# Two slots at a time in TensorE's attention loop on the even cores

**Trace summary.** One profiled execution on the slowest core, in us unless ns is written; L12 is line 12 of the kernel. 1 busy time (PEld: TensorE's weight loads), 2 busy tenths in 40 slices (PEclk: granted clock), 3 DMA queues, 4 the chain that ended last, 5 costly groups with the idle time before them and its releaser, 6 DMA issues. The chain is left out here.

```text
span 2886.6 us, 47619 instructions; the slowest of 8 cores (2831.2 to 2886.6 us)
## 1 busy us (share of the span) xinstructions
PE 2534.0 (88%) x15356; PEld 1334.5 (46%) x15442; DVE 1392.6 (48%) x2681; ACT 1237.3 (43%) x1903; POOL 418.4 (14%) x518
## 2 busy tenths in 40 slices
PE   6899989698853499959999999989995999999996
PEld 2433434234531266634555555446662555555542
DVE  1433322123118577757634443357775753444367
ACT  1546756687743278764111111127775411111143
POOL 3000000000004201044201110210114420111022
PEclk9999999899986699989999999999997999999998
DMA  9222030400115600022012220210004016422013
GB/s 151 53 66 73 19 84 12 93 25 26 51 51 160 180 12 13 9 40 49 4 30 34 45 37 1 45 23 12 13 9 73 17 20 111 82 45 37 1 44 104
DMA packets 105635, 140.88 MB, mean 49 GB/s; under 512 B 8190, under 2 KB 83376, under 8 KB 105268
## 3 DMA queue, kind: packets, MB, share of 16 engines
q0 software_dynamic: 53744, 69.25, 15.1%
q1 hardware_dynamic: 45412, 58.04, 6.7%
q10 hardware_dynamic: 6240, 10.49, 1.2%
HBM read 164.85 MB, written 34.40 MB: 69 GB/s over the span
## 5 line engine op out<-in xcount | busy, mean ns | idle before, releaser
L2010 ACT ACTIVATE EF_gl<-psAll,pvc 128x427 bf16<-128x427 f32 (+1 forms) x264 | 163.2, 618 | 932.7 <-PE psAll L1955 932.5
L820 ACT ACTIVATE EA_ex<-psAll 128x1024 bf16<-128x1024 f32 (+4 forms) x600 | 447.9, 767 | 200.4 <-PE psAll L743 91.5
L2095 DVE SCALAR_TENSOR_TENSOR EF_h<-psAll,pvc,EF_gl 128x427 bf16<-128x427 f32 (+1 forms) x264 | 174.9, 663 | 598.3 <-ACT EF_gl L2010 577.2
L2081 DVE TENSOR_TENSOR EX<-EX,psAll 128x427 f32<-128x427 f32 x480 | 262.5, 590 | 3.9 <-PE psAll L1933 3.7
L1952 PE MATMUL psAll<-EXB,EWA 128*128 128x427 bf16 x1056 | 216.0, 348 | 35.5 <-POOL EXB L1851 35.5
L1574 ACT ACTIVATE EL_ex<-psAll,bias_l 128x1024 bf16<-128x1024 f32 (+3 forms) x240 | 209.1, 891 | 47.6 <-PE psAll L1507 46.5
L1933 PE MATMUL psAll<-EF_h,EF_WB 128*128 128x427 bf16 (+1 forms) x1056 | 228.9, 346 | 0.5 <-DVE EF_h L2095 0.5
L1955 PE MATMUL psAll<-EXB,EWA 128*128 128x427 bf16 x1056 | 217.3, 349 | 0.0
L1933 PE MATMUL psAll<-EF_h,EWA 128*128 128x427 bf16 x1056 | 214.6, 345 | 0.0
L1952 PE MATMUL psAll<-EXB,EF_WB 128*128 128x427 bf16 (+1 forms) x1056 | 213.3, 345 | 0.0
L1955 PE MATMUL psAll<-EXB,EF_WB 128*128 128x427 bf16 (+1 forms) x1056 | 212.9, 344 | 0.0
(11 more groups left out here) (161 smaller groups left out, 3554.7 us busy)
## 6 DMA issues: line engine op xcount, KB each, us to landing
EWA<-w POOLq DMA_DIRECT2D x54, 256.0 KB, 8.7
EL_r<-rspill SPq DMA_DIRECT2D x24, 427.0 KB, 5.1
x0spill<-EX ACTq DMA_DIRECT2D x6, 1708.0 KB, 18.9
EX<-x0spill POOLq DMA_DIRECT2D x6, 1708.0 KB, 12.8
y<-EX SPq DMA_DIRECT2D x12, 854.0 KB, 4.3
EF_WB<-w POOLq DMA_DIRECT2D x36, 256.0 KB, 16.2
EA_xr<-xk SPq DMA_DIRECT2D x24, 256.0 KB, 3.3
EA_rd<-denspill SPq DMA_DIRECT2D x48, 128.0 KB, 3.0
```

The lines of the kernel that those rows point to most:

```text
L820: a.activation(out=ex[n % NEX][:, :, lo:w], in_=B.ps[:, 2 * (n % 2):2 * (n % 2) + 2, lo:w], func=AF.Exp, scale=0.125).then_inc(exp_d, 1)
L2010: a.activation(out=gl[n % 2][0:cw, 0:w], in_=B.bank(2 + n % 2)[0:cw, 0:w], func=AF.Gelu, bias=B.pcol(l, PV_B1G, c0 // 128)[0:cw, :]).then_ ...
L2081: v.tensor_add(out=xs, in0=xs, in1=src).then_inc(rsd, 1)
L2095: v.scalar_tensor_tensor(out=h2[i % 2][0:cw, k, 0:w], in0=B.bank(n % 2)[0:cw, 0:w], scalar=B.pcol(l, PV_B1A, c0 // 128)[0:cw, :], in1=gl[n ...
```

**Old kernel.**

| what | us |
|---|---|
| median of 3 runs | 2888.48 |
| profiled execution, span of core 4 (the slowest core) | 2886.6 |
| spans of the other even cores (0, 2, 6) | 2883.3, 2881.3, 2883.8 |
| spans of the odd cores (1, 3, 5, 7) | 2831.2, 2833.5, 2832.7, 2838.3 |
| core 4, first and last 64-row score matmul | 69.7, 691.4 |
| core 4, stretch 690 to 770 (the sixth tile): TensorE busy, ScalarE busy | 63.82, 53.43 |
| core 4, stretch 515 to 533: TensorE busy, ScalarE busy | 0.88, 0.81 |

**Computes.**

```python
def _L0_attn_ref(x, W_q, W_k, W_v, W_o):      # x: (4, 4096, 1024), 16 heads of 64
    Q, K, V = (proj(W_q), proj(W_k), proj(W_v))
    scores = jnp.einsum('bhqd,bhkd->bhqk', Q, K) * DK ** (-0.5)
    scores = jnp.where(causal, scores, -jnp.inf)
    attn = jax.nn.softmax(scores, axis=-1)
    out = jnp.einsum('bhqk,bhkd->bhqd', attn, V)
    return out.transpose(0, 2, 1, 3).reshape(b, s, d) @ W_o.T
...
x = _layernorm(x + _L0_attn_ref(x, ...))
x = _layernorm(x + _L0_ffn_ref(x, ...))
```

**Patch.** On even cores the loop over slots takes two slots per step: scores of both, then group matmuls of both, then values of both. Each list keeps its own order, and the odd cores' loop is as it was.

```diff
-                for s in range(P.NSLOT + 1):
-                    if s < P.NS:
-                        scores(s)
-                    for n, j in P.matmuls.get(s, []):
-                        group_matmul(n, j)
-                    for n in P.values.get(s, []):
-                        values(n)
+                step = 2 if R.resident else 1
+                for s0 in range(0, P.NSLOT + 1, step):
+                    both = range(s0, s0 + step)
+                    for s in both:
+                        if s < P.NS:
+                            scores(s)
+                    for s in both:
+                        for n, j in P.matmuls.get(s, []):
+                            group_matmul(n, j)
+                    for s in both:
+                        for n in P.values.get(s, []):
+                            values(n)
```

**Outcome.** The kernel now needs 0.53% more time.

The changed kernel takes 2904.57 us (median of 6 runs) against 2888.84 us for the kernel before on the same chips (6 runs); the ratio is 1.0053 with a 95% interval of 1.0038 to 1.0068. It is slower by about 15 us, or 0.5%, where 22 us less were forecast.

What follows compares the result with a forecast made beforehand. The even cores were taken to set the time, TensorE limiting most of attention's tiles two to five. Saving 148 x 0.2 = 30 us less 8 given back made 22 us, hence 2867 us, range 2854 to 2885.

Steps and rivals of the forecast that it cites:

- the even cores' attention sets the time: Even cores set the time by some 45 us; TensorE limits most of attention's tiles two to five.
- two slots' scores issued together save 0.2 us: 64-row scores, tiles one to five: one entry and one exit of about 0.1 us each saved; 148 x 0.2 = 30 us.
- merges: Pairs of slots that save array-shape changes; forecast 0, 16, 28, 48 and 56 in tiles one to five, none in the sixth.
- only 8 of the 30 us saved are given back: Fifth and sixth tiles: scores waiting on the exponential just ahead of the pair cost 4 us in each.
- The wait at ScalarE's inversions: Fifth tile: pairs wait more where ScalarE also inverts a denominator; no separate size, within the 4 us there.
- the wait in the steady stream: Fifth tile: two slots fall from 2.36 to 2.15 us against exponentials of 2.04 starting 0.49 late; some 0.05 us a pair.
- the strongest way to a slower kernel: Sixth tile: ScalarE dry 0.49 us per pair, 84 x 0.49 = 41 us less 30 saved, about 2899 us; slower had chance 0.07.

**Why the prediction was wrong.**

The forecast was 2867 us, 22 less; the kernel took about 15 us more. A slot is one block of 128 keys for two heads on TensorE: two score matmuls, some matmuls of projections, two value matmuls. The change takes slots in pairs, 302 of them on an even core. ScalarE makes the exponentials between scores and values. Times of attention are from its first to its last exponential, the mean of the four even cores in one profiled execution.

**The main cause** is the pairs that straddle a pause of ScalarE. 48 times, between two exponentials, ScalarE inverts the denominators of a pair of heads, and the scores of the slots behind are held up meanwhile. One slot at a time, TensorE does a slot's projection and value matmuls while it waits; in a pair these stand behind the held scores. When only the 48 pairs at the inversions were made, the kernel took 1.0073 times the time of before (1.0056 to 1.009), attention 13.9 us more; when all pairs but these were made, it took 0.9992 (0.9981 to 1.0004), attention 4.4 us less. Without inversions on ScalarE, attention in pairs was 4.7 us shorter than one slot at a time, where with them it was 15.7 us longer.

The steps of the prediction, one by one:

- **That the even cores' attention sets the time: right.** Attention on those cores grew by 15.7 us and the kernel with it; the odd cores stayed at 2833 to 2837 us.
- **That two slots' scores issued together save 0.2 us of changing the array between full and 64-row work: right as a price.** Four score matmuls in a row take 0.53 us to the next full-array matmul where two times two took 0.64, and one entry of 0.1 us falls away. With the inversions off ScalarE, the fourth tile of queries became 6.3 us shorter for 48 such merges, about two thirds of the 9.6 that the price gives.
- **That only 8 of the 30 us saved are given back, 4 in the fifth tile and 4 in the sixth: this is the step that failed.** It came out of two sizes. The wait at ScalarE's inversions was named, but got no price of its own. It is the larger part: in the fifth tile the next scores came after 2.16 us, not 1.29, so one pause cost 0.87 us, and the inversions as a whole made the change 20.4 us dearer (15.7 + 4.7). The other is the wait in the steady stream, taken as 0.05 us a pair. With the inversions gone, 42 merges in the last six pairs of heads of the fifth tile shortened them by 0.7 us, where 8.4 were to be saved; the other 7.7 us are about 0.14 us for each of the 54 pairs of slots there. In all, pairs without inversions gained 4.7 us of attention and not 22.
- **That the strongest way to a slower kernel is the sixth tile, with ScalarE dry for 0.49 us in each of 84 pairs, 41 us: wrong in size and, for the most part, in place.** The kernel was slower, and near the 2899 us that this way gave, but not by this path, so that nearness is luck. The tile grew by 8.1 us, by 7.8 with pairs in it alone, and by 2.7, alike on all four cores, with the inversions gone: so much of this way was there.

**What stays open.** In the profiled executions the two halves of the change, +13.9 with the pairs at the inversions and -4.4 with the others, add to 9.5 us of attention, 6 less than the 15.7 of the full change. The kernel's times show no such gap: 0.73% and -0.08% make 0.65%, against 0.53% for the full change, within the intervals. So the 6 us may be the scatter of single executions. The full change also spent some 19 us more at TensorE's lower clock, which neither half did; whether that adds time of its own is argued, not shown, as no run held the clock fixed. The run with pairs only in the first four tiles spent as much, and lost 6.3 us in two tiles whose order was not changed. Nor is it shown why the second and third tile gain nothing from 44 merges; their lengths differ by 1 to 4 us between cores of one run. In the sixth tile single executions differ by as much as the halves of the change do.

**What to carry to other kernels.**

TensorE took its matmuls in order here, so the instructions behind a wait were what it couldn't do while it waited. Before grouping work by kind to save a fixed cost, look for the places where the partner engine pauses, and count the independent work that moves from ahead of the blocked instruction to behind it, at its full price each time. A steady-state sum of a pair's period misses this. It also has to ask whether the partner engine can use what is saved: where ScalarE then stood idle, 42 merges gave 0.7 us. Where the grouping is worth having, leave it out at the pauses: 48 exceptions among 302 pairs took away the loss of 15.7 us of attention. Whether a gain is left after that is not shown: attention was 4.4 us shorter in one execution, and the kernel's time was the same within its interval.

**What the runs showed of the hardware.**

- Each change between full-array and 64-row matmuls costs about 0.1 us of TensorE, whether two or four 64-row matmuls stand between the changes (0.32 and 0.53 us for 512 columns to the next full-array start, where full-array matmuls of 512 columns start 0.22 us apart).
- The granted clock of one kernel differs between cores that run the same program on different data: after the change 0.92 on core 0 and 0.95 on core 4 over the fifth tile, with tile lengths of 196.9 and 191.1 us.
